# The last cross attention's scores: keys stacked in 96 rows, or three products on 32-row blocks

### Which function is being tuned?

```python
def _L1_xattn_ref(x, y, Wq, bq, Wk, bk, Wv, bv, Wkv_dca, bkv_dca, ..., Wo, bo):
    ...                                   # H = 16 heads, HD = 16, QDIM = 256, DCA = 16
    k_dca = _ln(kv_dca[:, :, 0], kn_dca_w, kn_dca_b)   # the last 16 rows of y, weights of their own
    v_dca = kv_dca[:, :, 1]
    q = _ln((x @ Wq + bq).reshape(b, s1, H, HD), qn_w, qn_b)
    kv = jnp.concatenate([y_main @ Wk + bk, y_main @ Wv + bv], axis=-1).reshape(b, s2, H, 2 * HD)
    k = _ln(kv[..., :HD], kn_w, kn_b)
    v = kv[..., HD:]
    ...
    ctx = _attn(qT, k.transpose(0, 2, 1, 3), v.transpose(0, 2, 1, 3))       # softmax(q k^T HD^-0.5) v
    ctx_dca = _attn(qT, k_dca.transpose(0, 2, 1, 3), v_dca.transpose(0, 2, 1, 3))
    ...
    return (ctx + ctx_dca) @ Wo + bo

x = x + _L0_xattn_ref(_layernorm(x), ctx_1024, ...)   # cross attention, 16 heads of 128
x = x + _L0_attn_ref(_layernorm(x), ...)              # causal self attention
x = x + _L0_ffn_ref(_layernorm(x), ...)               # quantised feed forward
x = x + _L1_xattn_ref(_layernorm(x), ctx_1024, ...)   # the attention of this change
x = x + _L1_attn_ref(_layernorm(x), ...)              # single-headed attention
x = x + _L1_ffn_ref(_layernorm(x), ...)               # mixture of 16 experts
```

### Which lines change?

The stacking is gone: the DMAs between SBUF tiles, the stacked queries and ScalarE's copies of them. The queries of eight heads (128 rows) are transposed as they are, and VectorE writes a high and a low part, even and odd heads in columns of their own with the other heads' rows zero. A score is then three products that add up in PSUM, each of 32 rows (two heads) and 256 columns; the four blocks of 32 rows write to four banks. A batch is eight heads with two chunks: 24 products, whose four banks are two of the three pairs. The sums, their copies and transposes go by eight heads as well, and the parts of the last rows are placed at other batches. The tiles are laid out anew; half of the experts' down weights are loaded earlier, the other half in mid-attention. The rows with k's and v's bias are loaded with this block's first weights, and `key_bias` runs inside the first attention's last steps (i = 28 of 32) and not behind them. One warm-up before the scores has 5 products and not 9, another 2 and not 3.

```diff
-        xb_bk_row = at("xb_bk_row", 62 * KB, [1, 2 * D])
+        xb_bk_row = at("xb_bk_row", 76 * KB, [1, 2 * D])
...
-        xb_kT = [at(f"xb_kT{n}", o * KB, [PW, NC * P], F32R) for n, o in enumerate((156, 164, 172, 180, 24, 64, 72, 88))]
...
-        xb_qT2 = at("xb_qT2", 80 * KB, [PW, PAIRS, 2 * S], F32R)
+        xb_qhi = at("xb_qhi", 80 * KB, [P, 2, 2, S], F32R)
+        xb_qlo = at("xb_qlo", 82 * KB, [P, 2, 2, S], F32R)
         pair_mask = sb("pair_mask", [P, 2])
-        QT_BANKS = ((6, 0, 2), (7, 2, 4), (2, 4, 8))
-        xb_qn = at("xb_qn", 98 * KB, [P, PAIRS, 3, 2 * HD], F32R)
...
-        LAST_BATCHES = {8: 0, 12: 1, 28: 6, 32: 8, 40: 11, 44: 12}
+        LAST_BATCHES = {8: 0, 12: 1, 24: 6, 28: 8, 44: 11, 48: 12}
+        HALF_UNITS = UNITS // 2
...
+            for j, name in enumerate(("L1_xattn_bk", "L1_xattn_bv")):
+                sp.dma_start(xb_bk_row[:, j * D:(j + 1) * D], a[name].rearrange("(o n) -> o n", o=1)).then_inc(M["xb_wkv_loaded"], 16)
...
-            for j, name in enumerate(("L1_xattn_bk", "L1_xattn_bv")):
-                sp.dma_start(xb_bk_row[:, j * D:(j + 1) * D], a[name].rearrange("(o n) -> o n", o=1)).then_inc(M["ffb_loaded"], 16)
...
-            def stack_keys(t, loaded):
-
-                def quadrant(j, part, n):
-
-                    sp.dma_start(xb_kT[t * TILE // 2 + n][j * QUAD_ROWS:(j + 1) * QUAD_ROWS, :].bitcast(F32),
-                                 part[n * QUAD_ROWS:(n + 1) * QUAD_ROWS, :].bitcast(F32)).then_inc(loaded, 16)
-
-                sp.wait_ge(M["xb_k_high"], (t + 1) * TBLOCKS)
-                for j, n in ((0, 0), (2, 1), (0, 1), (2, 0), (0, 2), (2, 3), (0, 3), (2, 2)):
-                    if t == 0 and n == 2 and j == 0:
-                        sp.wait_ge(M["ff_normed"], B)
-                    quadrant(j, xb_khi[t], n)
-                sp.wait_ge(M["xb_k_low"], (t + 1) * TBLOCKS)
-                for n in (2, 0, 3, 1):
-                    quadrant(1, xb_klo[t], n)
...
-            stack_keys(0, M["xb_kT0_loaded"])
-
+            def down_weights(first, last):
+
+                for e in range(first, last, 4):
+                    sp.dma_start(mo_down[:, e:e + 4, :, :].rearrange("p e i n -> p e (i n)"),
+                                 a["L1_ffn_down_proj"][e:e + 4].rearrange("e (p i) n -> p e (i n)", i=IC)).then_inc(M["mo_down_loaded"], 16)
+
+            sp.wait_ge(M["ff_normed"], B)
+            sp.wait_ge(M["ff_h_psum"], 1)
+            down_weights(0, E // 2)
...
-            stack_keys(1, M["xb_kT1_loaded"])
...
-            sp.wait_ge(M["xb_s_psum"], UNITS // 2 - 2)
-            for e in range(0, E, 4):
-                sp.dma_start(mo_down[:, e:e + 4, :, :].rearrange("p e i n -> p e (i n)"),
-                             a["L1_ffn_down_proj"][e:e + 4].rearrange("e (p i) n -> p e (i n)", i=IC)).then_inc(M["mo_down_loaded"], 16)
+            sp.dma_start(mo_r[:, :], a["L1_ffn_router_w"]).then_inc(M["mo_r_loaded"], 16)
+
+            sp.wait_ge(M["xb_s_psum"], HALF_UNITS // 2)
+            down_weights(E // 2, E)
...
-            act.wait_ge(M["xb_qk_high"], 1)
-            act.activation(xb_qn[:, :, 1, :], xb_qn[:, :, 0, :].bitcast(F32), ACT.Copy).then_inc(M["xb_qk_high2"], 1)
-            for g, (bank, first, last) in enumerate(QT_BANKS):
-                act.wait_ge(M["xb_qT_psum"], g + 1)
-                if g == 1:
-                    act.wait_ge(M["xb_qT_lower"], 1)
-                act.activation(xb_qT2[:, first:last, 0:S], ps[0:PW, bank, 0:(last - first) * S].rearrange("p (n s) -> p n s", s=S), ACT.Copy,
-                               scale=pair_mask[0:PW, 0:1]).then_inc(M["xb_qT_upper"], 1)
...
+                        elif i == NC // 2 * NG - 4:
+                            key_bias()
...
-            key_bias()
...
-            chained(dve.tensor_tensor(heads(xb_qk[:, :]), heads(xb_qk[:, :]), vec(xb_gain, 1), ALU.add))
-            by_pair = xb_qk[:, :].rearrange("p (n i) -> p n i", i=2 * HD)
-            dve.tensor_copy(xb_qn[:, :, 0, :], by_pair).then_inc(M["xb_qk_high"], 1)
-            dve.wait_ge(M["xb_qk_high"], 1)
-            dve.tensor_tensor(xb_qn[:, :, 2, :], by_pair, xb_qn[:, :, 0, :].bitcast(F32), ALU.subtract).then_inc(M["xb_qk_low"], 1)
+            dve.tensor_tensor(heads(xb_qk[:, :]), heads(xb_qk[:, :]), vec(xb_gain, 1), ALU.add).then_inc(M["xb_qk_done"], 1)
+            def queries(t):
+
+                q = ps[:, 1, t * S:(t + 1) * S]
+                dve.tensor_tensor(xb_qhi[:, t, :, :], q.unsqueeze(1).to_broadcast([P, 2, S]), pair_mask[:, :].unsqueeze(2).to_broadcast([P, 2, S]),
+                                  ALU.mult).then_inc(M["xb_qT_high"], 1)
+                dve.wait_ge(M["xb_qT_high"], t + 1)
+                for i in range(2):
+                    last = dve.scalar_tensor_tensor(out=xb_qlo[:, t, i, :], in0=q, scalar=pair_mask[:, i:i + 1], in1=xb_qhi[:, t, i, :].bitcast(F32),
+                                                    op0=ALU.mult, op1=ALU.subtract)
+                last.then_inc(M["xb_qT_low"], 1)
+
+            dve.wait_ge(M["xb_qT_psum"], 1)
+            queries(0)
             dve.wait_ge(M["sb_w_psum"], 5)
-            dve.tensor_copy(sb_vo[:, :, :], ps[:, SB_BANKS[4], :].rearrange("p (k d) -> p k d", k=KC)).then_inc(M["sb_w_done"], 1)
-            for g in (1, 0, 2):
-                bank, first, last = QT_BANKS[g]
-                if g == 1:
-                    dve.wait_ge(M["xb_qT_psum"], 2)
-                else:
-                    dve.wait_ge(M["xb_qT_upper"], g + 1)
-                dve.tensor_scalar(xb_qT2[:, first:last, S:2 * S], ps[0:PW, bank, 0:(last - first) * S].rearrange("p (n s) -> p n s", s=S),
-                                  pair_mask[0:PW, 1:2], None, ALU.mult).then_inc(M["xb_qT_lower"], 1)
+            dve.tensor_copy(sb_vo[:, :, :], ps[:, SB_BANKS[4], :].rearrange("p (k d) -> p k d", k=KC)).then_inc(M["sb_vo_done"], 1)
+            queries(1)
...
-            def sums_copy(n):
-
-                dve.wait_ge(M["xb_pv_done"], (n + 1) * NC // 2)
-                dve.tensor_copy(xb_oh[:, n * S:(n + 1) * S], ps[:, n % 2, n * S:(n + 1) * S]).then_inc(M["xb_oh_done"], 1)
+            def sums_copy(t):
+
+                dve.wait_ge(M["xb_pv_done"], (t + 1) * HALF_UNITS // 2)
+                dve.tensor_copy(xb_oh[:, t * 2 * S:(t + 1) * 2 * S], ps[:, t, 0:2 * S]).then_inc(M["xb_oh_done"], 1)
...
-            last_rows(0)
-            last_rows(1)
+                dve.tensor_copy(xb_qfT[:, kc, :], ps[:, kc, kc * S:(kc + 1) * S]).then_inc(M["xb_oT_done"], 1)
+
+
+            for stage in (0, 1, 5, 6, 8):
+                last_rows(stage)
             sums_copy(0)
-            last_rows(5)
             outputs(0)
-            last_rows(6)
-            last_rows(8)
+            outputs(1)
+            for stage in (10, 11, 12):
+                last_rows(stage)
+            joined(0)
             sums_copy(1)
-            last_rows(10)
-            outputs(1)
-            last_rows(11)
-            last_rows(12)
-            joined(0)
-            sums_copy(2)
             outputs(2)
-            sums_copy(3)
             outputs(3)
             joined(1)
...
-            warm_up(9, QT_BANKS[0][0])
-            pe.wait_ge(M["xb_qk_high2"], 1)
-            pe.wait_ge(M["xb_qk_low"], 1)
-            for bank, first, last in QT_BANKS:
-                for j in range(first, last):
-                    done = pe.transpose(ps[0:PW, bank, (j - first) * S:(j - first + 1) * S], xb_qn[:, j, :, :].bitcast(F32).rearrange("p b i -> p (b i)"), ident[:, :])
-                done.then_inc(M["xb_qT_psum"], 1)
-
-            def scores_t(m):
-
-                n, c = m // NC, m % NC
-                if m == 0:
-                    pe.wait_ge(M["xb_kT0_loaded"], 12 * 16)
+            warm_up(5, 6)
+            pe.wait_ge(M["xb_qk_done"], 1)
+            for t in range(2):
+                last = pe.transpose(ps[:, 1, t * S:(t + 1) * S], xb_qk[:, t * P:(t + 1) * P], ident[:, :])
+            last.then_inc(M["xb_qT_psum"], 1)
+
+
+            def scores_t(b):
+
+                t, first = b // (NC // 2), b % (NC // 2) * 2
+                if b == 0:
+                    pe.wait_ge(M["xb_k_high"], TBLOCKS)
+                    pe.wait_ge(M["xb_k_low"], TBLOCKS)
                     pe.wait_ge(M["sb_w_done"], 4)
-                    warm_up(3, 4)
-                if m == UNITS // 2:
-                    pe.wait_ge(M["xb_kT1_loaded"], 12 * 16)
-                if m == 0 or m == 2:
-                    pe.wait_ge(M["xb_qT_upper"], m // 2 + 1)
-                    pe.wait_ge(M["xb_qT_lower"], 2)
-                if m == 4:
-                    pe.wait_ge(M["xb_qT_upper"], 3)
-                    pe.wait_ge(M["xb_qT_lower"], 3)
-                    pe.wait_ge(M["sb_w_done"], 5)
-                if m >= 6 and m % 2 == 0:
-                    pe.wait_ge(M["xb_p_done"], m // 2 - 2)
-                for t in range(2):
```

(155 more changed lines are left out.)

17 lines of the change are left out of this document (5 added, 12 removed).

### What did one profiled run look like?

How to read it: one execution, slowest core, us unless ns; L and a number is a source line. 1 busy time by engine, 2 the same in 40 slices (tenths; PEclk the granted TensorE clock), 3 DMA queues, 4 the chain that set the end, 5 groups by cost and what they waited for, 6 DMA issues and landing times.

```text
span 321.8 us, 5958 instructions; the slowest of 8 cores (317.2 to 321.8 us)
## 1 busy us (share of the span) xinstructions
PE 300.9 (94%) x2420; PEld 237.5 (74%) x2420; DVE 188.5 (59%) x330; ACT 180.5 (56%) x280; POOL 89.7 (28%) x111
## 2 busy tenths in 40 slices
PE   7799999999999999999998979879699999998886
PEld 2586688888999999999998957546466787854452
DVE  1898897894777767545562335688847343214351
ACT  2786779868533333334343338769567898941130
POOL 2198999878700000000000010014480030002000
PEclk9999999999999999999999979999899999999998
DMA  6994079805300300001000940041999992089000
GB/s 141 340 321 137 1 241 281 309 5 80 107 3 0 65 2 0 2 0 35 1 2 35 174 71 0 2 130 36 206 211 238 241 272 101 2 217 224 19 2 4
DMA packets 23893, 34.26 MB, mean 106 GB/s; under 512 B 7285, under 2 KB 18874, under 8 KB 22970
## 3 DMA queue, kind: packets, MB, share of 16 engines
q1 hardware_dynamic: 23866, 33.88, 40.4%
HBM read 26.50 MB, written 0.03 MB: 82 GB/s over the span
## 4 chain that ended last, share of the span: by engine, by line
PE 78%; DVE 8%; DMA 6%; ACT 3%; issue 2%; POOL 1%; SPq 1%; POOLq 0%; DVEq 0%; ACTq 0%
PE ps L1664 17%; PE ps L1939 5%; PE ps L1959 5%; PE ps L1633 5%; PE ps L1613 4%; PE ps L1611 4%; PE ps L1635 4%; PE ps L1612 4%; PE ps L1634 4%; DMA b_all<-in_L_ffn_b 3%; DMA wk<-in_L_xattn_Wk 2%; PE ps L1547 2%; PE ps L1591 2%; PE ps L2103 1%; PE ps L1575 1%
## 5 line engine op out<-in xcount | busy, mean ns | idle before, releaser
L824 ACT ACTIVATE p_sb<-s_sb,shift 128x1024 f32<-128x1024 f32 x32 | 36.9, 1152 | 57.1 <-DVE s_sb L1105 57.1
L1664 PEld LDWEIGHTS ps<-ctx_nat,p_sb 128*128 128x128 f32 x512 | 61.8, 191 | 4.1 <-ACT p_sb L824 1.7
L1664 PE MATMUL ps<-ctx_nat,p_sb 128*128 128x129 f32 x512 | 62.6, 275 | 1.1 <-ACT p_sb L824 1.1
L1105 DVE TENSOR_TENSOR s_sb<-ps,k_stats 128x1024 f32<-128x1024 f32 x32 | 39.2, 1224 | 36.1 <-PE ps L1613 32.4
L666 POOL TENSOR_TENSOR k_stats<-k_stats,neg_half 128x16 f32<-128x16 f32 x16 | 46.4, 2902 | 1.3
L1116 DVE TENSOR_REDUCE k_stats<-sq 128x4 f32<-128x512 f32 x64 | 42.9, 684 | 4.4 <-ACT sq L812 3.0
L812 ACT ACTIVATE sq<-ps 128x512 f32<-128x512 f32 x64 | 38.1, 598 | 8.1 <-DVE k_stats L1116 2.5
L969 ACT ACTIVATE xb_p<-ps,xb_shift 128x1024 f32<-128x1024 f32 x32 | 33.8, 1117 | 3.8 <-PE ps L1959 3.1
L1633 PE MATMUL ps<-wk_hi,ctxT_hi 128*128 128x512 f32 x64 | 27.9, 436 | 3.0 <-DVE wk_lo L1084 3.0
L1611 PE MATMUL ps<-q_hi,ctxT_hi 128*128 128x512 f32 x64 | 27.8, 435 | 0.0
L1613 PE MATMUL ps<-q_hi,ctxT_lo 128*128 128x512 f32 x64 | 25.2, 394 | 0.0
(11 more groups left out here) (393 smaller groups left out, 517.4 us busy)
## 6 DMA issues: line engine op xcount, KB each, us to landing
xb_kT<-xb_khi SPq DMA_DIRECT2D x16, 256.0 KB, 5.2
mo_gate<-in_L_ffn_gate_proj SPq DMA_DIRECT2D x4, 896.0 KB, 14.1
mo_up<-in_L_ffn_up_proj SPq DMA_DIRECT2D x4, 896.0 KB, 11.1
mo_down<-in_L_ffn_down_proj SPq DMA_DIRECT2D x4, 896.0 KB, 12.1
wq<-in_L_xattn_Wq SPq DMA_DIRECT2D x2, 1024.0 KB, 11.5
wo<-in_L_xattn_Wo SPq DMA_DIRECT2D x1, 2048.0 KB, 17.9
w<-in_L_ffn_w SPq DMA_DIRECT2D x2, 1024.0 KB, 7.4
xb_kT<-xb_klo SPq DMA_DIRECT2D x8, 256.0 KB, 5.0
```

The costliest lines, as they stand in the source:

```text
L1105: dve.tensor_tensor(s_sb[:, i % 2, :, :].rearrange("p c (h s) -> p c h s", h=G), ps[:, score_bank(i):score_bank(i) + 2, :].rearrange("p c ...
L1664: last = pe.matmul(at, p_sb[:, i % 2, t, h * S:(h + 1) * S], ctx_nat[:, c, 0:C + 1], start=first and h % 2 == 0, stop=(c2 == NC // 2 - 1 a ...
```

### What were the times without the change?

| | |
|---|---|
| device time, median of 3 runs | 325.24 us (323.63 to 343.27) |
| the profiled execution's own time | 323.48 us |
| its span, slowest core (cores 317.2 to 321.8) | 321.8 us |
| PE busy | 300.9 us (94%) |
| ACT busy | 180.5 us (56%) |
| DVE busy | 188.5 us (59%) |
| `xb_p` exponentials (line 969), 32 of 128x1024 | 33.8 us |
| scores (line 1939), 128 of 96 rows x 256 columns | 19.4 us |
| sums (line 1959), 512 of 127 rows x 128 columns | 17.3 us |
| granted TensorE clock, cores 4 and 5 (the two longest) | 0.982 |
| granted TensorE clock, core 1 (318.2 us) | 1.000 |

### What happened to the run time?

The kernel now needs 0.66% more time.

The kernel did not get faster. The ratio of the new time to the old is 1.0066, with a 95% interval of 1.0036 to 1.0097: slower by 0.66%, about 2.1 us. The medians are 327.96 us after (20 runs) and 326.48 us before (20 runs, the three shown above among them). The slow runs of either kernel, those over 1.5% above its fastest (six of the 20 after, the one of the page among them), are in the medians and not in the ratio. The forecast was 320.0 us, 1.3% faster.

The account below looks back on a forecast made before the run. TensorE (2.16 us a batch) and ScalarE (2.23 us) were taken as almost level bounds of the last cross attention. Gains of 1.4 + 1.9 + 1.0 = 4.3 us from about 324.3 us gave 320.0 us, between 315.5 and 325.5 us.

Parts of the forecast that it names:

- The middle of the loop: Mid-loop in the last cross attention: the wait for the last rows' softmax becomes shorter, about 1 us gained.
- The scores hide under the exponentials, and the loop stays at ScalarE's pace: Attention loop: 24 products take 0.9 us, fitting with hand-overs under one exponential of 1.115 us; about 2.3 us a batch.
- The way to slower: Attention loop: 24 products take 1.27 us or more, batches 2.7 us, 6.4 us lost, 326.5 us; over 2% slower 0.08.
- The way to the first score: Ahead of the loop: the stacked queries' copies and transposes go, first exponential about 1.1 us earlier.
- The end of the attention: After the loop: two groups of heads to divide and not one, giving back 0.7 us.
- The bias of k: After the first attention: TensorE's 1.9 us wait goes in full, and the clock drop behind it, counted as 1.0 us.
- The removed stacking DMAs: Stacking of the queries: these DMAs were not waited for, so their removal is worth nothing by itself.

### Why was the prediction wrong?

The forecast was 320.0 us, 1.3% faster than before; measured was 0.66% slower (1.0036 to 1.0097), about 2.1 us. The main cause is one wait in TensorE's own order. The change moved the transposes of the keys of the last 16 context rows from batch 7 of the attention loop to batch 6, three batches behind the product that starts them, while VectorE and GpSimd need 9.2 us for these keys (2.93 us of it one power on GpSimd). TensorE stood idle for 1.9 us on every core, and on five of eight its clock then fell to half, which takes 1.70 us of work. With the two parts put back by one batch and nothing else, the kernel took 0.9968 of the time of before (0.9942 to 0.9994), and first score to last sum fell from 42.9 to 39.9 us on the least disturbed core. With eight products put in the wait instead, the clock behind it stayed at 1.00 and that stretch was 1.2 us shorter, but the kernel took 1.0061 (1.0033 to 1.0088) as before: what the half clock costs the slowest core is not shown.

- **The middle of the loop, 1.0 us less because "the wait for the last rows' softmax in mid-loop becomes shorter": this is the step that failed.** The stretch from the first score to the last sum became 3.3 us longer on the least disturbed core (39.6 to 42.9 us). I looked at the one wait that the chain of before showed, and put the wait that the moved stages would make at nothing. The numbers were in the trace of before: the keys were ready 0.5 us ahead of their transposes, and a batch lasts about 2.2 us, so one batch less is a wait of about 1.7 us; 1.9 us was measured. The gain itself was too large as well. At the softmax TensorE stood idle for 0.4 us and not for 1 us. That wait is gone, but a new one of 1.35 us came at the loop's start, where the second batch waits for the first exponential.
- **The scores hide under the exponentials, and the loop stays at ScalarE's pace: right in the main.** Groups of four products of 32 rows start 0.115 us apart, and a batch's 24 need 1.02 us from their release to the next exponential, just under the 1.11 us of one, with gaps of 0.15 us or less between the exponentials for up to seven in a row (ten with the faults out). They are not hidden in full: with 8 of the 24 left out, 3.7 us of TensorE's time in all, the stretch was 1.2 to 1.7 us shorter, and the whole kernel 0.2%, within both intervals. With both faults out of the way, the early transposes and the loads in the loop, it takes 39.5 us, and 39.6 us before: cheaper scores bought nothing in it, as 32 exponentials are 35.6 to 35.7 us of it in either kernel. The way to slower that the forecast named, a loop paced by its scores, did not come (its 6.4 us on top of 320.0 make 326.4 and not 326.5 us).
- **The way to the first score, 1.1 us less: right, and more.** It became 1.6 us shorter (5.9 to 4.3 us).
- **The end of the attention, 0.7 us more: right**, 0.6 us (6.6 to 7.2 us).
- **The bias of k, 1.9 us and 1.0 us of clock: too large.** Both were real on core 5, where the page was taken, and went with the early bias (the granted clock there rose from 0.67 to 1.00 in one stretch of 4 us). But six of the eight cores waited 0.6 us or less. The time is that of the slowest of eight cores, and with this part alone in the kernel before it took 0.9987 (0.9957 to 1.0016): 0.4 us, 1.4 us at most, and not 2.9. I had put one core's wait down as every run's.
- **The removed stacking DMAs, put at nothing: no run tried them alone, and I did not price the loads that came forward into the loop.** While the DMA engines were full of weights, TensorE stopped for 0.5 to 2.4 us at fixed places of its instruction stream, on some cores; one core of the kernel before did so too, for 2.1 us. With the parts later and half of the experts' down weights loaded at their old place, the ratio went from 0.9968 to 0.9947 and the stop near 275 us was on no core; with all loads out of the loop no core stopped. The Trainium skill ("Runtime: NRT & Kernel Launch", Instruction fetch mechanics) says that instructions are fetched in blocks of 16 KiB over a DMA queue of the sequencer's own, at a cost that is mostly hidden; the 19 packets of 0.31 MB in the instruction queue of before agree with the block, and the 2.37 us stop, ended after one such packet, shows it not hidden.

The four terms as measured, 1.6 us gained, 3.3 and 0.6 us lost, and 0.4 us for the bias, make 1.9 us slower, against 2.1 us. With the early transposes and the second load put back the loop is level, and they make 1.4 us faster, against 1.7 us (0.9947, with an interval of 0.9915 to 0.9978).

### What carries over to other kernels?

When a stage of a side chain is moved in an in-order engine's program, count the batches between its producer and its consumer, and hold them against the other engines' chain between the two; a wait of 1.9 us there, with the clock falling behind it, made the stage 3.0 us longer. Count the buffers too when batches become coarser: with two of three pairs filled by the first batch, the second began with a wait of 1.35 us. A wait on one core is worth its full length only if the slowest core of most runs has it. Large loads that are brought forward beside a stage with many small TensorE instructions should be looked at for stops without a releaser, core by core.

### What did the runs show of the hardware?

- Products on four blocks of 32 rows, each to a bank of its own, ran at 0.115 us for four of 256 columns in float32r, 29 ns each, against 144 ns for one of 96 rows in the kernel before (8 in 1.15 us). The Trainium skill ("TensorEngine Tiling (Array Packing)", Gotcha 1: PSUM Pressure) asks for different banks for different row tiles; the kernel does so, and no run here tried one bank.
- An idle TensorE of 1.9 us was followed by a stretch at 1.2 GHz on five of eight cores (0.67 on core 1 over 4 us), each time 1.70 us of work; with products in the wait no core had it there. The three cores spared were those whose clock had fallen some 13 us before, behind a wait of 1.35 us that all eight cores had. In the kernel before, waits of 1.4 and 1.9 us were followed by such a drop on two cores, and waits of 0.2 and 0.6 us at the same place on two others were not.
- TensorE can stop for want of instructions: 2.37 us on one core with full DMA engines, at a place where other cores and kernels stop as well. These places are 126 to 129 products (with as many weight loads) or a multiple apart, and every such stop ended 2.2 to 2.8 us after a packet of 16 KB in the instruction queue had started; with no loads beside the loop there was none on eight cores.
